# One copy a step earlier, the ranks' products three steps later, two VectorE stages swapped in an attention and mixture-of-experts kernel

## The chip, the core and the metric

The kernel runs on one core of a Trainium2 chip. The metric is the device time of one execution in microseconds (us); lower is better. Five engines work from queues of their own, in order: TensorE (PE, its weight loads PEld), VectorE (DVE), ScalarE (ACT), GpSimd (POOL) and SyncE (SP), which issues most transfers. They meet only through semaphores.

## The reference

One transformer layer over x of shape (4, 1024, 128), 4096 tokens. Attention with 16 heads of size 8 and a relative position bias, then a mixture of 64 experts (8 chosen per token out of 4 of 8 groups, at most 128 tokens per expert) beside a shared expert:

```python
xn = layernorm(x) * ln_g + ln_b                      # x itself normalised first
q, k, v = split(xn @ w_qkv + b_qkv)
attn = softmax(q @ k.T * scale + rel_bias)
x = x + layernorm((attn @ v) @ w_out + b_out)
h = layernorm(x)
scores = sigmoid(h @ gate_weight.T)
sfc = scores + e_bias                                # choose 4 groups by their two best, then 8 experts
topk_w = 2.5 * scores[topk] / sum(scores[topk])
# each token goes to its 8 experts, in the order of arrival, the 129th and later dropped
out = sum_k topk_w[k] * (silu(h @ w1[e].T) * (h @ w3[e].T)) @ w2[e].T
shared = (silu(h @ shared_gate.T) * (h @ shared_up.T)) @ shared_down.T
x = x + layernorm(out + shared)
```

## The kernel before

Tokens are taken in 8 chunks of 512 (4 tiles of 128). `project_tokens` makes queries, keys and values; `attend_and_route` does the attention and, interleaved with it, the routing of the chunks already attended; `run_experts` and `finish` do the rest. The change is in `attend_and_route` alone.

**Units and steps.** The attention has 32 units (`ALL_UNITS`), each half a sequence of queries (512) by 4 heads; 4 units make a chunk. A unit has 32 steps: at step j the scores of one head and one tile of keys are multiplied (`scores_t`, L1646), and ScalarE takes their exponential out of the bank (L1550). The scores go through a ring of three PSUM banks (`st_bank`), which other small products use too: `ring_places` writes out the order of all users, and a bank is reused when the copy three places before has freed it. At steps 7, 11, ... 35 four exponentials are multiplied with the values (`times_values`, L1655) into `pv_bank`, so the last group of a unit (step 35) is issued at step 3 of the next unit, behind that step's scores; the first group of that next unit, at step 7, overwrites the bank. In between ScalarE copies it out: `out_copy` (L1485), at step `J_UOUT`, waits for all eight groups. From `unit_out` SyncE moves the sums on.

**Row maxima.** For the softmax shift TensorE also multiplies row scores, a pair at every even step (`row_scores`, L307), and VectorE takes their maximum (`row_max`, L318). There are two buffers: a pair waits for the maximum two pairs before it. The shift of a unit is turned by TensorE at step 19 (23 in the first two units).

**Routing.** In the four units behind a chunk its routing is spread over the steps by hand, in two tables: `EVEN`, and `TIGHT` for the last four units. A place is (unit in the chunk, step); for GpSimd (unit, tile of 4 steps). In unit 3 VectorE finds the eight best and marks them, GpSimd makes `chosen` (L1382), TensorE multiplies it to `ranks` (`ranks`, L1698 to L1701), ScalarE copies these (`copy_ranks`, L1528), GpSimd makes the sort keys (`slots`, L1392 on), VectorE finds the largest (`largest_keys`, `slot_keys`, L1073, L1078), and GpSimd scatters rows to the experts' table (`scatter`, L1411), 32 per chunk, one per tile with a delay of about two units.

**The last chunk.** Behind the attention its routing runs by pairs of tiles on VectorE: `choose_pair`, then two `shared_h` (the products of the shared expert, L1084 and L1086), then `pair_slots`, which makes the pair's keys. TensorE interleaves the ranks (`tile_rank`) with the shared expert's matmuls. GpSimd meanwhile scatters what is left of the chunk before, and then the last chunk, and only when all have landed are the experts' rows loaded (L193).

Of the kernel before, what the change touches and what calls it, by code (L numbers as in the profile page):

```python
# [327 lines left out]
def project_tokens(nc, x, ln_g, ln_b, w_qkv, b_qkv, w_rel_rows, q_table, k_table, ident_in, ident,  # L328
# [322 lines left out]
P_SLOTS = 16  # L651

PV_AFTER = (7, 11, 15, 19, 23, 27, 31, 35)
J_UOUT, J_BO = 4, 10
BO_UNIT = 2


# [1 line left out]


EVEN = {
    "ring": {"y": (0, 28), "xf": (2, 3), "logits": (2, 6), "ranks": (3, 14)},
    "norm_y": ((1, 9), (1, 11), (1, 13), (1, 15)), "norm_xf": ((1, 27), (1, 29), (1, 31), (2, 1)),
    "recip": (0, 14), "stats_y": ((1, 0), (1, 2)), "moments_y": (1, 4), "stats_x1": ((1, 18), (1, 20)), "moments_x1": (1, 22),
    "gate": ((2, 8), (2, 10), (2, 12), (2, 14)), "top1": (2, 18), "is_top": (2, 20), "count": (2, 22), "second": (2, 24),
    "gsum": (2, 26), "same": (2, 28), "above": (2, 30), "grank": (3, 2), "best": ((3, 4), (3, 6)), "mark": ((3, 8), (3, 10)),
    "sum": (3, 14), "quotient": (3, 16), "weights": (3, 18), "keys": ((3, 22), (3, 24)),
    "normalise": (0, 6), "out_norm": (1, 1), "residual": (1, 4), "res_norm": (1, 6), "gate_one": (2, 1), "biased": (2, 4), "tops": (2, 5),
    "alone": (2, 6), "order": (2, 7), "keep": (3, 0), "choose": (3, 2), "slots": (3, 4),
}  # L670
TIGHT = {
    "ring": {"y": (0, 28), "xf": (1, 28), "logits": (1, 31), "ranks": (3, 4)},
    "norm_y": ((1, 9), (1, 10), (1, 11), (1, 12)), "norm_xf": ((1, 23), (1, 24), (1, 25), (1, 26)),
    "recip": (0, 14), "stats_y": ((1, 0), (1, 2)), "moments_y": (1, 4), "stats_x1": ((1, 16), (1, 18)), "moments_x1": (1, 18),
    "gate": ((2, 6),) * PER, "top1": (2, 10), "is_top": (2, 10), "count": (2, 12), "second": (2, 16),
# [60 lines left out]
def attend_and_route(nc, q_image, k_image, v_columns, bias_q_image, bias_k_image, consts, later, x_in, stacks, rows_of, w13, w2_t, table, results):  # L736
# [6 lines left out]
    with ExitStack() as ctx:  # L743
# [21 lines left out]
        y = sb("y", [P, PER, DIM])  # L765
# [27 lines left out]
        keys = sb("keys", [P, PER * TOPK])  # L793
# [58 lines left out]
        def put_shift(sp, n):  # L852
            _, half, g = unit_of(n)
            sp.wait_ge(bank_free, after(place["shift", n]))
            for side in range(SIDES):
                for p in range(SHIFT_ROWS):
                    r, first = SHIFT_AT[side] + p, (p * SIDES + side) * SIDE_HEADS * PER
                    sp.dma_start(q_stack[g][r:r + 1, half, SIDE_HEADS * side:SIDE_HEADS * (side + 1)].rearrange("o h i -> o (h i)"),
                                 shiftT[first:first + SIDE_HEADS * PER, :]).then_inc(shift_in, 16)
# [6 lines left out]
        def _(sp):  # L866
# [23 lines left out]
            for n in range(ALL_UNITS):  # L890
# [8 lines left out]
                if n >= UNITS - GROUPS + 1 and (half == 1 and g >= 1 and b < B - 1 or half == 0 and g == 0 and b > 0):  # L899
                    done_b, _, done_g = unit_of(n - 1)  # L900
                    if done_b == 0 and done_g == 0:
                        for a in range(2):
                            sp.wait_ge(stacks.q_stored[a], 16 * CHUNKS // 2)
                            sp.wait_ge(stacks.k_stored[a], 32 * CHUNKS // 2)
                            sp.wait_ge(stacks.v_stored[a], 16 * CHUNKS // 2)
                    sp.wait_ge(bank_ready, after(place["step", n * STEPS - 1]))
                    sp.wait_ge(pv_done, n * TILES_T)
                    load_group(sp, stacks, q_image, k_image, v_columns, done_b + 1, done_g)
# [33 lines left out]
        def _(dve):  # L942
# [137 lines left out]
            def shared_h(c):  # L1080
                dve.wait_ge(s_sig_done, c + 1)
                if c >= 2:
                    dve.wait_ge(s_down, c - 1)
                V.tensor_tensor(s_h[c % 2], s_pair[c % 2][:, 0:CHUNK], s_sig[c % 2], ALU.mult).then_inc(s_half, 1)  # L1084
                dve.wait_ge(s_half, c + 1)
                V.tensor_tensor(s_h[c % 2], s_pair[c % 2][:, CHUNK:2 * CHUNK], s_h[c % 2], ALU.mult).then_inc(s_h_done, 1)  # L1086
# [59 lines left out]
            def then(ins):  # L1146

                nonlocal steps
                steps += 1
                ins.then_inc(dve_step, 1)  # L1150
                dve.wait_ge(dve_step, steps)
# [65 lines left out]
            def pair_slots(v):  # L1217

                mine, of8 = slice(PAIR * v, PAIR * (v + 1)), slice(PAIR * v * TOPK, PAIR * (v + 1) * TOPK)
                by_tile = lambda a: a.rearrange("p (o d) -> p o d", o=1).to_broadcast([P, PAIR, E])  # L1220
                dve.wait_ge(tile_ranks, PAIR * (v + 1))
                then(V.tensor_scalar(key[:, mine, :], ranks_sb[:, mine, :], float(CAP), float(2 * SLOT_ROWS), ALU.is_ge, ALU.mult))
                then(V.tensor_tensor(key[:, mine, :], key[:, mine, :], ranks_sb[:, mine, :], ALU.add))
                then(V.tensor_tensor(key[:, mine, :], key[:, mine, :], by_tile(k["slot_base"][:]), ALU.add))
                then(V.tensor_tensor(key[:, mine, :], key[:, mine, :], chosen[:, mine, :], ALU.mult))
                for t in range(PAIR * v, PAIR * (v + 1)):
                    ins = V.max(keys[:, t * TOPK:(t + 1) * TOPK], key[:, t, :])
                then(ins)
                V.tensor_scalar(keys_i[LAST % 2][:, of8], keys[:, of8], -1.0, None, ALU.add).then_inc(tile_keys, 1)
# [11 lines left out]
            residual_moments()  # L1241
            for v in range(PER // PAIR):
                choose_pair(v)
                shared_h(2 + 2 * v)
                shared_h(3 + 2 * v)
                pair_slots(v)
            shared_h(6)
            shared_h(7)

# [375 lines left out]
        def _(pe):  # L1625
# [12 lines left out]
            def scores_t(s):  # L1638
                n, j = s // STEPS, s % STEPS
                _, half, g = unit_of(n)  # L1640
                tile, h = j // HG, j % HG
                own = slice(0, STACK_ROWS[h // SIDE_HEADS])
                if j == 0:
                    pe.wait_ge(shift_in, (n + 1) * PUT)
                at = place["step", s]
                M(bank(at)[:], k_stack[g][own, tile // PER, h, tile % PER * P:(tile % PER + 1) * P],  # L1646
                  q_stack[g][own, half, h, :], start=True, stop=True).then_inc(bank_ready, 1)
# [569 lines left out]
```

## Time and profile before

| | us |
|---|---|
| median of 3 runs | 1079.69 (1079.29 to 1082.32) |
| the profiled execution | 1079.77 |
| its span, first to last instruction | 1077.6 |

| engine | busy us | share of the span |
|---|---|---|
| PE | 881.5 | 82% |
| DVE | 814.2 | 76% |
| ACT | 687.1 | 64% |
| POOL | 559.9 | 52% |

The shares are means over stages that differ: up to 85 us the projections, to 840 the attention with the routing, to 925 the routing of the last chunk, then experts and sum. A wait in a listing belongs to the engine whose idle time it ends, and counts only where that engine is the one that the others wait for. TensorE's granted clock is a share of its full 2.4 GHz.

### The profile page before, as it was taken

The numbers are of one execution on the slowest core, as the hardware profiler recorded it, in microseconds if no ns is written. First come the engines' busy times: TensorE is split into PE (matmuls) and PEld (weight loads), VectorE is DVE, ScalarE is ACT, GpSimd is POOL, SyncE is SP. The second block draws the span as 40 slices with busy tenths as digits, with TensorE's granted clock in tenths as the row PEclk, the third lists the DMA queues.
The fourth block names the chain that finished last, engine by engine and source line by source line (L and its number), as shares of the span: only waits on it lengthen the run. The fifth ranks groups of instructions, "written<-read, shape, count | busy, mean of one in ns | idle before, by whom it ended". The sixth has DMA issues, their size and how long they took to land. (4 is left out here: it accounts for less than half of the span.)

```text
span 1077.6 us, 16455 instructions
## 1 busy us (share of the span) xinstructions
PE 881.5 (82%) x5114; PEld 280.8 (26%) x5190; DVE 814.2 (76%) x1335; ACT 687.1 (64%) x1416; POOL 559.9 (52%) x730
## 2 busy tenths in 40 slices
PE   6647899999999999999999999999997553376375
PEld 3311222222222222222222222222221232264132
DVE  5797888889988988999898899899882262143057
ACT  5714777787788778778877877877787321163013
POOL 6780120023454745555474555646458777277735
PEclk9866999999999999999999999999999876586589
DMA  4894333011233231123322212100024000440197
GB/s 132 262 257 91 85 90 94 14 40 40 68 87 136 96 96 44 42 50 95 110 83 93 44 40 50 41 6 5 16 84 161 16 2 4 135 120 24 45 402 274
DMA packets 110717, 96.35 MB, mean 89 GB/s; under 512 B 51486, under 2 KB 86592, under 8 KB 109222
## 3 DMA queue, kind: packets, MB, share of 16 engines
q1 hardware_dynamic: 93382, 88.12, 27.2%
q0 software_dynamic: 14336, 4.25, 1.8%
q10 hardware_dynamic: 2912, 2.93, 1.3%
q8 instruction: 41, 0.67, 0.3%
q14 instruction: 46, 0.38, 0.1%
HBM read 49.36 MB, written 65.24 MB: 106 GB/s over the span
## 5 line engine op out<-in xcount | busy, mean ns | idle before, releaser
L318 DVE TENSOR_REDUCE half_max<-s_pair 128x2 f32<-128x1024 f32 x512 | 605.9, 1215 | 69.3 <-PE s_pair L307 65.5
L1550 ACT ACTIVATE probs<-st_bank 128x512 f32<-128x512 f32 x1024 | 541.8, 603 | 157.5 <-PE st_bank L1646 155.5
L1411 POOL DMA_INDIRECT table<-rows,keys_i x256 | 256.4, 1002 | 137.9 <-issue 67.6
L1646 PE MATMUL st_bank<-q_stack,k_stacks 98*128 98x512 bf16 (+1 forms) x948 | 297.9, 387 | 13.6 <-ACT probs L1550 10.1
L1655 PE MATMUL pv_bank<-probs,values 128*9 128x512 f32 x2048 | 268.9, 595 | 8.2 <-ACT unit_out L1485 4.2
L307 PE MATMUL s_pair<-k_stacks,q_stack 64*128 64x512 bf16 x1024 | 202.9, 396 | 22.4 <-DVE half_max L318 17.2
L307 PEld LDWEIGHTS s_pair<-k_stacks,q_stack 64*128 64x128 bf16 x1024 | 49.1, 93 | 340.8 <-DVE half_max L318 179.6
L1646 PEld LDWEIGHTS st_bank<-q_stack,k_stacks 98*128 98x128 bf16 (+1 forms) x1024 | 76.8, 97 | 161.1 <-issue 80.5
L1864 POOL DMA_INDIRECT results<-out,ids x64 | 62.4, 975 | 37.0 <-ACT out L1926 21.7
L1300 POOL CAST shift<-minus_max 128x16 bf16<-128x16 f32 x32 | 6.5, 203 | 106.2 <-DVE minus_max L324 106.2
L1881 DVE SCALAR_TENSOR_TENSOR behind<-probs,const_behind 128x256 f32<-128x256 f32 (+15 forms) x16 | 4.8, 299 | 65.3 <-PEq L743 30.2
L2113 ACT ACTIVATE const_xfT<-const_xfT,lessE,rstdE 128x128 f32<-128x128 f32 x32 | 13.4, 483 | 58.2 <-POOL lessE L2106 58.2
L1655 PEld LDWEIGHTS pv_bank<-probs,values 128*9 128x9 f32 x2048 | 31.9, 88 | 62.4 <-issue 53.2
L1951 PE MATMUL s_pair<-const_ident,probs 128*128 128x128 f32 x64 | 14.0, 357 | 28.9 <-PEq L743 28.9
L1926 ACT ACTIVATE out<-psY,w_cur 128x128 f32<-128x128 f32 x64 | 18.3, 368 | 23.6 <-PE psY L1973 23.3
L1911 ACT COPY xeT<-s_pair 128x512 f32<-128x512 f32 x16 | 9.4, 587 | 35.4 <-PE s_pair L1951 35.4
L1973 PE MATMUL psY<-k_stacks,h 64*128 64x128 f32 x128 | 15.0, 368 | 18.7 <-DVE h L1899 18.7
L2068 DVE TENSOR_TENSOR probs<-probs 128x1024 f32<-128x1024 f32 (+1 forms) x5 | 5.0, 997 | 33.0 <-PEq L1803 33.0
L1349 POOL TENSOR_SCALAR scores<-scores 128x256 f32<-128x256 f32 x7 | 6.1, 866 | 33.1 <-ACT scores L1521 33.1
L1478 ACT CAST shiftT<-st_bank 32x128 bf16<-32x128 f32 x32 | 7.9, 246 | 24.0 <-PE st_bank L1666 24.0
L1316 POOL TENSOR_TENSOR att<-sums_t,recip_t 128x512 f32<-128x512 f32 x7 | 8.9, 1272 | 26.2 <-DMA recip_t<-packed 26.2
L1991 PE MATMUL psY<-const_shared,const_ident 128*128 128x512 f32 x8 | 6.1, 910 | 18.3 <-DMA results<-out,ids 18.3
(271 smaller groups left out, 895.6 us busy)
## 6 DMA issues: line engine op xcount, KB each, us to landing
results<-zeros SPq DMA_DIRECT2D x8, 2048.0 KB, 7.4
table<-blank SPq DMA_DIRECT2D x8, 772.0 KB, 6.0
probs<-table SPq DMA_DIRECT2D x16, 386.0 KB, 3.4
q_stack<-q_image SPq DMA_DIRECT2D x96, 64.0 KB, 2.6
k_stacks<-k_image SPq DMA_DIRECT2D x96, 64.0 KB, 2.8
k_image<-k_piece SPq DMA_DIRECT2D x16, 256.0 KB, 3.2
table<-rows,keys_i POOLq DMA_INDIRECT x256
k_stacks<-results SPq DMA_DIRECT2D x2, 2048.0 KB, 17.2
```

Of the source, the lines that this page charges most:

```text
L307: mm = nc.tensor.matmul(stacks.s_pair[slot % S_SLOTS][:, side * CHUNK:(side + 1) * CHUNK], stacks.q[g][own, half, head, tile * P:(tile + 1 ...
L318: nc.vector.tensor_reduce(halves[:, h:HG:SIDE_HEADS, tile, half], stacks.s_pair[slot % S_SLOTS][:].rearrange("p (s k) -> p s k", s=SIDES), ...
L1411: pool.indirect_dma_start(out=table, out_offset=bass.IndirectOffsetOnAxis(ap=keys_i[c % 2][:, pick:pick + 1], axis=0), in_=rows[c % 2][:, ...
L1550: A.activation(probs[:, s % P_SLOTS, :], st_bank[at % ST_BANKS][:], ACT.Exp).then_inc(bank_free, 1)
L1646: M(bank(at)[:], k_stack[g][own, tile // PER, h, tile % PER * P:(tile % PER + 1) * P], q_stack[g][own, half, h, :], start=True, stop=True) ...
L1655: mm = M(pv_bank[PART * h:PART * h + VW, :], values[:, n % GROUPS, tile, VW * h:VW * (h + 1)], probs[:, (s + h) % P_SLOTS, :], start=(tile ...
L1864: pool.indirect_dma_start(out=results, out_offset=bass.IndirectOffsetOnAxis(ap=ids[a][:, q:q + 1], axis=0), in_=out[a][:, q, :], in_offset ...
L1911: A.copy(xeT[r % 2][:], psX[r % 2]).then_inc(xeT_ready, 1)
L1926: A.activation(out[r % OUT_DEEP][:, q, :], psY[r % 2][q % 2][:, q // 2 * P:(q // 2 + 1) * P], ACT.Copy, scale=w_cur[r % OUT_DEEP][:, q:q + ...
L1951: mm = nc.tensor.transpose(psX[a][:, q * P:(q + 1) * P], xe[r % DEEP][:, q, 0:DIM], ident[:])
L1973: mm = M(psY[a][q % 2][:, m * P:(m + 1) * P], h[a][half:half + F, m * P:(m + 1) * P], down_w[r][half:half + F, m * DIM:(m + 1) * DIM], sta ...
L2113: ins = nc.scalar.activation(whole[:, t, :], whole[:, t, :], ACT.Identity, scale=rstd[:, t:t + 1], bias=less[:, t:t + 1])
```

## The change

Four edits. `J_UOUT` goes from 4 to 3: `out_copy` stands behind the exponential of step 3. The ring place `ranks` goes from (3, 14) to (3, 17) in `EVEN` and from (3, 4) to (3, 8) in `TIGHT`, and with it the products on TensorE and their copy on ScalarE. The place `keys` in `EVEN` goes from steps 22 and 24 to 24 and 26. For the last chunk `pair_slots` goes ahead of the two `shared_h`.

```diff
-J_UOUT, J_BO = 4, 10
+J_UOUT, J_BO = 3, 10
...
 EVEN = {
-    "ring": {"y": (0, 28), "xf": (2, 3), "logits": (2, 6), "ranks": (3, 14)},
+    "ring": {"y": (0, 28), "xf": (2, 3), "logits": (2, 6), "ranks": (3, 17)},
...
-    "sum": (3, 14), "quotient": (3, 16), "weights": (3, 18), "keys": ((3, 22), (3, 24)),
+    "sum": (3, 14), "quotient": (3, 16), "weights": (3, 18), "keys": ((3, 24), (3, 26)),
...
 TIGHT = {
-    "ring": {"y": (0, 28), "xf": (1, 28), "logits": (1, 31), "ranks": (3, 4)},
+    "ring": {"y": (0, 28), "xf": (1, 28), "logits": (1, 31), "ranks": (3, 8)},
...
                 choose_pair(v)
+                pair_slots(v)
                 shared_h(2 + 2 * v)
                 shared_h(3 + 2 * v)
-                pair_slots(v)
```

On ScalarE, at the start of a unit (here the second; L1550 are the exponentials of its steps, out of the three ring banks, L1485 the copy of the sums):

```order
 L1550 ACTIVATE probs<-st_bank0 128x512
 L1550 ACTIVATE probs<-st_bank1 128x512
-L1550 ACTIVATE probs<-st_bank2 128x512
-L1485 COPY unit_out<-pv_bank 128x512
+L1485 COPY unit_out<-pv_bank 128x512
+L1550 ACTIVATE probs<-st_bank2 128x512
```

The copy has passed the exponential of step 4.

On TensorE, around the ranks' products of the first routed chunk, steps 13 to 18 of unit 7 (L1646 scores, L1655 value products, L307 row products, L1698 on the ranks):

```order
 L1646 MATMUL st_bank<-q_stack,k_stacks 128x512 x2
 L307 MATMUL s_pair<-k_stacks,q_stack 128x512 x2
-L1646 MATMUL st_bank<-q_stack,k_stacks 128x512
+L1646 MATMUL st_bank<-q_stack,k_stacks 128x512 x2
+L1655 MATMUL pv_bank<-probs,values 9x512 x4
+L307 MATMUL s_pair<-k_stacks,q_stack 128x512 x2
+L1646 MATMUL st_bank<-q_stack,k_stacks 128x512 x2
 L1698 MATMUL st_bank<-chosen,before 128x64
 L1701 MATMUL st_bank<-sofar,ones 128x64
```

Three scores, a group of value products and a pair of row products that stood behind the ranks now stand ahead of them.

On VectorE, in the last chunk, behind the choice for the first two tiles (L1214 its last operation, L1084 and L1086 the shared expert's products, L1222 to L1229 the keys):

```order
 L1214 SCALAR_TENSOR_TENSOR rows1<-chosen,rows1 128x2x64
-L1084 TENSOR_TENSOR probs<-s_pair0,probs 128x512
-L1086 TENSOR_TENSOR probs<-s_pair0,probs 128x512
-L1084 TENSOR_TENSOR probs<-s_pair1,probs 128x512
-L1086 TENSOR_TENSOR probs<-s_pair1,probs 128x512
 L1222 TENSOR_SCALAR key<-ranks_sb 128x128
...
 L1229 TENSOR_SCALAR keys_i1<-keys 128x16
+L1084 TENSOR_TENSOR probs<-s_pair0,probs 128x512
+L1086 TENSOR_TENSOR probs<-s_pair0,probs 128x512
+L1084 TENSOR_TENSOR probs<-s_pair1,probs 128x512
+L1086 TENSOR_TENSOR probs<-s_pair1,probs 128x512
```

The keys have passed four products of the shared expert.

## Rows read from the trace of the kernel before

**Rows 1.** Busy time by stretch: us, then each engine (x instructions), PEclk, DMA share, GB/s.

```profile
138.00:806.00 668.00, 635.46 (x3851) 160.55 (x3921) 606.14 (x823) 524.15 (x1056) 316.67 (x445) 1.00 0.23 63
...
840.00:925.00 85.00, 34.54 (x135) 22.07 (x131) 31.91 (x109) 16.83 (x39) 62.68 (x69) 0.71 0.05 7
925.00:1078.00 153.00, 91.43 (x548) 59.50 (x548) 61.97 (x200) 46.68 (x128) 87.15 (x105) 0.75 0.51 176
```

**Rows 2.** Waits of TensorE, 85 to 841: who waited for whom, total us, times, longest.

```profile
PE st_bank L1646 <- ACT probs L1550: 10.1, 54, 0.5
PE s_pair L307 <- DVE half_max L318: 9.0, 24, 0.9
PE st_bank L1698 <- POOL chosen L1382: 8.1, 7, 2.1
...
PE pv_bank L1655 <- ACT unit_out L1485: 4.2, 24, 0.2
```

**Rows 3.** Timeline of units 8 to 9: start, us, engine, operation [idle before <- releaser].

```profile
304.33 2.06 ACT L1550 ACTIVATE probs<-st_bank 128x512 f32<-128x512 f32 x4 [0.63 <-PE st_bank L1646]
...
305.30 1.05 PE L1655 MATMUL pv_bank<-probs,values 128*9 128x512 f32 x8
...
307.03 0.60 ACT L1550 ACTIVATE probs<-st_bank 128x512 f32<-128x512 f32 x1 [0.64 <-PE st_bank L1646]
...
307.52 0.58 ACT L1485 COPY unit_out<-pv_bank 128x512 f32<-128x512 f32 x1
307.69 0.38 PE L1646 MATMUL st_bank<-q_stack,k_stacks 128*128 128x512 bf16 x1 [0.16 <-ACT probs L1550]
...
308.24 1.04 PE L1655 MATMUL pv_bank<-probs,values 128*9 128x512 f32 x8 [0.17 <-ACT unit_out L1485]
```

**Rows 4.** Timeline, end of the last unit: value products and their copy.

```profile
837.95 2.19 PE L1655 MATMUL pv_bank<-probs,values 128*9 128x512 f32 x16
...
840.21 0.59 ACT L1485 COPY unit_out<-pv_bank 128x512 f32<-128x512 f32 x1 [1.17 <-PE pv_bank L1655]
```

**Rows 5.** Timeline of units 13 to 14, where xf is turned at step 3.

```profile
423.69 0.58 ACT L1485 COPY unit_out<-pv_bank 128x512 f32<-128x512 f32 x1
...
424.85 0.38 PE L1646 MATMUL st_bank<-q_stack,k_stacks 128*128 128x512 bf16 x1
...
425.16 1.04 PE L1655 MATMUL pv_bank<-probs,values 128*9 128x512 f32 x8
```

**Rows 6.** Timeline of TensorE, unit 15, around the ranks' products.

```profile
453.16 0.39 PE L1646 MATMUL st_bank<-q_stack,k_stacks 128*128 128x512 bf16 x1
454.38 0.20 PE L1698 MATMUL st_bank<-chosen,before 128*128 128x64 bf16 x1 [0.83 <-POOL chosen L1382]
...
454.80 0.38 PE L1646 MATMUL st_bank<-q_stack,k_stacks 128*128 128x512 bf16 x1
...
459.93 0.39 PE L307 MATMUL s_pair<-k_stacks,q_stack 64*128 64x512 bf16 x2
```

**Rows 7.** Timeline of VectorE, units 14 and 15.

```profile
426.57 1.23 DVE L318 TENSOR_REDUCE half_max<-s_pair 128x2 f32<-128x1024 f32 x1 [1.33 <-PE s_pair L307]
...
456.01 0.31 DVE L1050 TENSOR_SCALAR wsum<-wsum 128x4 f32<-128x4 f32 x1
456.52 1.23 DVE L318 TENSOR_REDUCE half_max<-s_pair 128x2 f32<-128x1024 f32 x1 [0.20 <-PE s_pair L307]
...
458.50 1.21 DVE L318 TENSOR_REDUCE half_max<-s_pair 128x2 f32<-128x1024 f32 x1
```

**Rows 8.** Timeline of GpSimd: last wait, reading the ranks, first scatter of the last chunk.

```profile
806.31 0.87 POOL L1358 TENSOR_SCALAR masked<-is_top 128x256 f32<-128x256 f32 x1 [0.72 <-DVE is_top L992]
...
825.69 1.12 POOL L1392 TENSOR_SCALAR key<-ranks_sb 128x256 f32<-128x256 f32 x1
...
883.53 0.97 POOL L1411 DMA_INDIRECT table<-rows,keys_i  x1 [0.30 <-issue]
```

**Rows 9.** Timeline of VectorE: keys of the last chunk's first two tiles.

```profile
882.18 0.17 DVE L1229 TENSOR_SCALAR keys_i<-keys 128x16 uint32<-128x16 f32 x1
```

## The prediction, made before the changed kernel was run

> **What bounds the kernel.** I read four views: the busy times by stretch, the waits by engine, the timelines at the three places that the change touches, and GpSimd's timeline to its last wait. Times are in us.
>
> The busy times show three regimes [rows 1]. In the attention (138 to 806) TensorE works 635.5 of 668 at the full granted clock: it is the bound, and what it idles there is the most that a change of order can give. From 840 to 925 GpSimd works 62.7 of 85 (its scatters also have a fixed 0.30 between them), TensorE 34.5. From 925 on the experts run; the change does not touch them.
>
> The waits say what TensorE idles for in the attention [rows 2]: 10.1 for exponentials, 9.0 for VectorE's maxima, 8.1 for GpSimd's `chosen` ahead of the ranks' products (7 times, 2.1 the longest), 4.2 for `unit_out` ahead of the value products (24 times). The change aims at the last two.
>
> GpSimd's timeline says how much of a gain reaches the end. Its last real wait is at 806.31, for VectorE's `is_top`; after it its operations and scatters stand one behind the other until 925 [rows 1, 8]. So time won ahead of 806 brings the whole rest forward; time that TensorE wins after 806 only lets it wait earlier.
>
> **Part one: the copy of the value sums, one step earlier.** The copy of a unit's sums runs at step 4 of the next. In the boundary shown [rows 3] ScalarE's four exponentials of steps 0 to 3 end at 304.33 + 2.06 = 306.39; the last value products of the old unit end at 305.30 + 1.05 = 306.35. ScalarE then idles 0.64 until the scores of step 4 are there (307.03), starts the copy behind that exponential at 307.52, and ends it at 308.10. TensorE's next value products, which overwrite the bank, start at 308.24. They would follow the scores at 307.69 after 0.31 (424.85 to 425.16 where nothing holds them [rows 5]), so at 308.00: 0.24 lost.
>
> After the change the copy waits at step 3 for the value products. Queued behind it on ScalarE are the exponentials of step 4 on, and TensorE waits for these. The signal reaches ScalarE 0.07 after the products' end: 837.95 + 2.19 = 840.14, copy at 840.21 [rows 4]. So the copy starts at 306.42. ScalarE starts its instructions 0.49 apart (307.03, 307.52), so step 4 could start at 306.91, and its scores come at 307.03 anyway. The copy fits into ScalarE's idle time with 0.12 to spare, and the 0.24 goes. What is late next is nothing: the scores at 307.69 wait for step 4's exponential, which stays where it is. The transfers out of `unit_out` on SyncE's queue start 1.1 earlier, and their only reader is the sums' reciprocal, late in the unit.
>
> Of the 31 boundaries six hold the turning of xf at step 3. There the copy does not delay TensorE today: it ends at 424.27, the scores at 424.85 stand behind the logits, and the value products follow after the usual 0.31 [rows 5]. Nothing is won. Of the other 24 with a wait, 17 stand on the path: those into units 1 to 5, 8, 9, 12, 13, 16, 17, 20, 21, 24, 25, 28 and 29. Those into units 7, 11, 15, 19, 23 and 27 fall into a stretch that VectorE bounds (below), and the one into unit 30 comes after the maxima that lead to GpSimd's wait at 806.31. 17 x 0.24 = 4.1. Bounds: 0, if the copy only trades places, to 24 x 0.24 = 5.8.
>
> The Trainium skill, in Perfetto Trace Analysis, section Tensor Engine Instruction, speaks against this fit: a matmul's end in a trace is worked out from its size, and its semaphore is sent only when PSUM has acknowledged the last byte. The 0.07 of rows 4 holds that delay already, as far as one copy can show it; were the signal late by the 0.12 as well, the sum of this part would stay 4.1, and beyond that it falls.
>
> **Part two: the ranks' products three steps later.** In units 7, 11, ... 27, TensorE reaches the ranks' products after the scores of step 14 (453.16 + 0.31 = 453.47) and starts them at 454.38: 0.91 lost; the products themselves take 0.42 (to 454.80) and stay [rows 6]. At step 17 they are asked for some 2 later, when `chosen` is long there. So the wait goes, and VectorE is late next: from 426.57 to past 464 it runs without a pause, but for two small ones, one of them 0.20 at 456.52, where it waits for the row products behind the ranks [rows 7]. TensorE may be no more than two pairs of row products ahead of it. Before the ranks VectorE's times do not change, so `chosen` comes when it came and the 0.24 at this unit's boundary goes under in it. After them VectorE can start its next maximum 0.20 earlier, at 456.32, the end of the operation at 456.01. The maximum that began at 458.50 then ends at 458.50 + 1.21 - 0.20 = 459.51, and with 0.07 for the signal TensorE's row products, which stood at 459.93, start at 459.58. That is 0.35 won, not 0.91. Six units: 2.1. Bounds: 0, if VectorE takes it all, and 6 x (0.91 + 0.24) = 6.9, if it takes nothing.
>
> The copy of the ranks (ScalarE) moves with them and the bank that it frees is now the one that turns the next shift at step 19; it comes two exponentials before. The keys on VectorE move from steps 22 and 24 to 24 and 26, about 1 later; the scatters that need them stand some 3 later in GpSimd's queue. Both at nothing; if the cover were gone, the shift's turn would lose up to a copy, 0.42 x 6. In the last chunk the ranks move from step 4 to 8 of unit 31, behind 806. The wait of 2.1 there goes and buys nothing, since `chosen` is GpSimd's own; GpSimd reads the copied ranks at 825.69 [rows 8], and four steps take at most 2.70 (2.94 between the value products of rows 3, less 0.24), and the 2.1 of waiting is theirs to use. Nothing either way.
>
> **Part three: the first keys ahead of the shared products.** VectorE's work is the same, in another order. It now waits for the ranks' copy ahead of the shared products; queued behind are these, and TensorE's shared projections behind them. The keys of the first two tiles are there at 882.35 [rows 9]; the first scatter that needs them starts at 883.53, with the same 0.30 behind its predecessor as all the others [rows 8]. GpSimd did not wait, so 1.8 to 2.7 earlier keys give 0. The shared products come 1.8 later and end long ahead of 925. 0; bounds: a loss needs them 20 later, a gain would need a wait that is not there.
>
> **The sum.** 4.1 + 2.1 = 6.2. The profiled execution took 1079.77 (0.08 over the median shown): 1079.77 - 6.2 = 1073.6.
>
> **Rivals.**
> Only the copies pay: VectorE's stretch swallows the ranks. For: it is busy without a gap there. Against: the 0.20 that it waits. 1079.77 - 4.1 = 1075.7.
> The ranks pay in full, because VectorE's lag of two pairs suffices. For: TensorE waits only 9.0 for maxima today. Against: rows 7. 1079.77 - 4.1 - 6.9 = 1068.8.
> The change does not do what it says: the gain of the attention is not handed on, because GpSimd's chain to 925 has another start than 806, or the experts give it back. For: GpSimd bounds the last third. Against: it waited 0.72 at 806.31. 1079.8, give or take 1.
> The slower side: ScalarE's queue. If the signal of the value products comes later than 0.19 after their drawn end (307.03 - 0.49 - 306.35), step 4's exponential is pushed back by the excess, and with it the scores at 307.69 and the value products. At 0.43 a boundary gains nothing; at 0.83 it loses 0.40, and 17 x 0.40 = 6.8, less 2.1 from the ranks: 1084.5. Against: 0.07.
>
> **How the numbers follow.** Forecast 0.55, only the copies 0.15, ranks in full 0.08, not handed on 0.13, slower 0.05; 0.04 for mixtures at the edge. A measurement of this kernel can tell 0.3% (3.2) from no change. Forecast, copies alone, full ranks are beyond that: with 0.01 of the mixtures, faster 0.79; not handed on and half of the mixtures: same 0.15; slower 0.06. The likeliest's own range is 1071.5 to 1075.5. The range goes from 1069.5, short of the full ranks, to 1078, short of no gain.
>
> **What the profile of the changed kernel would show.** The wait of the value products for `unit_out` falls from 4.2 to under 0.5, and ScalarE's copy stands in the idle time ahead of step 4. The wait for `chosen` falls from 8.1 to about 0, while the wait for maxima grows from 9.0 by some 3 to 5: that growth is VectorE taking back what the ranks gave; if it does not grow, the ranks pay in full. GpSimd's wait for `is_top` moves from 806.31 to about 800.1, and from there to the experts nothing changes length. The forecast fails if the waits go but 806.31 does not move, or if exponentials begin to wait behind the copy.

## The result, and the profile after

The changed kernel took 1067.53 us in the median of 4 runs (1065.3 to 1070.66), the kernel before 1079.49 (4 runs, 1079.07 to 1082.32): ratio 0.9891, 95% interval 0.9872 to 0.9911. That is 12.0 less, where 6.2 were forecast, and below the forecast range of 1069.5 to 1078. The profiled execution took 1070.66 with a span of 1068.5, so it is 9.1 shorter than the profiled one of before.

The waits of TensorE in the changed kernel, 85 to 841 (total us, times, longest), answer to [rows 2]:

```profile
PE s_pair L307 <- DVE half_max L318: 11.6, 37, 0.9
PE st_bank L1646 <- ACT probs L1550: 10.0, 51, 0.5
PE st_bank L1672 <- DVE att L1157: 7.7, 1, 7.7
PE st_bank L1666 <- ACT probs L1550: 3.2, 16, 0.4
```

The waits for `chosen` (8.1) and for `unit_out` (4.2) are gone, and that for VectorE's maxima rose by 2.6. The single 7.7 for `att` is no new wait: it stands behind the attention, at 839.26, and the kernel before has the same one of 7.60 at 851.38, just outside this window.

The boundary from unit 8 to 9, ScalarE's timeline of the changed kernel (start, us, operation, idle before):

```profile
301.81 2.06 ACT L1550 ACTIVATE probs<-st_bank 128x512 f32<-128x512 f32 x4 [0.63 <-PE st_bank L1646]
303.89 0.58 ACT L1485 COPY unit_out<-pv_bank 128x512 f32<-128x512 f32 x1
304.51 2.06 ACT L1550 ACTIVATE probs<-st_bank 128x512 f32<-128x512 f32 x4
```

and TensorE's:

```profile
302.78 1.05 PE L1655 MATMUL pv_bank<-probs,values 128*9 128x512 f32 x8
...
305.17 0.38 PE L1646 MATMUL st_bank<-q_stack,k_stacks 128*128 128x512 bf16 x1 [0.16 <-ACT probs L1550]
305.48 1.05 PE L1655 MATMUL pv_bank<-probs,values 128*9 128x512 f32 x8
```

The copy starts 0.06 behind the value products' end (302.78 + 1.05 = 303.83), fits ahead of step 4's exponential, and the next value products follow the scores after 0.31 instead of 0.55 [rows 3].

TensorE around the ranks' products of unit 15 answers to [rows 6]:

```profile
450.52 0.39 PE L307 MATMUL s_pair<-k_stacks,q_stack 64*128 64x512 bf16 x2
450.85 0.61 PE L1646 MATMUL st_bank<-q_stack,k_stacks 98*128 98x512 bf16 x2
451.29 0.20 PE L1698 MATMUL st_bank<-chosen,before 128*128 128x64 bf16 x1
...
454.89 0.39 PE L307 MATMUL s_pair<-k_stacks,q_stack 64*128 64x512 bf16 x2 [0.16 <-DVE half_max L318]
```

No idle time stands ahead of the ranks. The row products at 454.89 are those that stood at 459.93.

GpSimd's timeline [rows 8], its last wait and the first scatter of the last chunk:

```profile
796.17 0.87 POOL L1358 TENSOR_SCALAR masked<-is_top 128x256 f32<-128x256 f32 x1 [0.72 <-DVE is_top L992]
...
873.77 0.97 POOL L1411 DMA_INDIRECT table<-rows,keys_i  x1 [0.30 <-issue]
```

The wait moved by 10.14 (forecast 6.2). From it to that scatter it was 77.22 and is 77.60. Busy times by stretch [rows 1]:

```profile
138.00:796.00 658.00, 633.45 (x3851) 159.24 (x3911) 602.04 (x822) 525.80 (x1055) 316.38 (x445) 1.00 0.23 63
830.00:916.00 86.00, 34.42 (x127) 22.14 (x125) 31.93 (x109) 16.13 (x38) 62.97 (x69) 0.68 0.05 7
916.00:1068.00 152.00, 89.19 (x548) 57.36 (x548) 61.96 (x200) 46.58 (x128) 86.95 (x105) 0.76 0.52 177
```

The attention is 10 shorter with the same work in it; TensorE now idles 24.5 of 658.

**A ledger.** To add such differences up I take, from each trace, the starts of the groups of value products (L1655, one every four steps). The distance from one to the next is 2.70 where nothing intervenes; what is over it is a stall or another product in the ring. A unit with ranks thus counts its ranks' products (0.42) and its shift's turn (0.27 where nothing waits), and these stay. Summed by place, from the first group to unit 30's:

| us over 2.70 | ranks (6 units) | boundaries (24) | y (7 units) | first group | first group to unit 30 | first group to `is_top` |
|---|---|---|---|---|---|---|
| before | 11.72 | 5.85 | 8.96 | 0.44 | 704.17 | 710.00 |
| after | 8.33 | 0.00 | 8.64 | 0.00 | 694.11 | 700.18 |

The four differences are 3.39 + 5.85 + 0.32 + 0.44 = 10.00, and the stretch to unit 30 is 10.06 shorter. y and the first group moved by chance: over the fourteen traces of this study y lay between 8.01 and 9.96 and the first group between 0 and 0.50, without regard to the edits. What the change did is thus the first two, 9.2 to unit 30, and 0.24 less, 9.0, to `is_top`, since the boundary into unit 30 lies behind the maxima that lead there. Where an expectation gives the moment of `is_top`, it is meant for a head like that of before, 96.32 to the first group; I compare the distance from that group, so that 802.2 reads as 705.9.

### The profile page after: what moved, and what is told of

It is laid out like the page before. It is cut to its first block and busy times, and to the rows that moved or that the text cites. A ratio compares the mean times of both kernels' runs of the same rounds, so it can differ in the third digit from the quotient of the medians.

```text
span 1068.5 us, 16455 instructions
## 1 busy us (share of the span) xinstructions
PE 878.4 (82%) x5114; PEld 278.6 (26%) x5190; DVE 811.2 (76%) x1335; ACT 689.2 (65%) x1416; POOL 559.6 (52%) x730
## 5 line engine op out<-in xcount | busy, mean ns | idle before, releaser
L1550 ACT ACTIVATE probs<-st_bank 128x512 f32<-128x512 f32 x1024 | 538.8, 601 | 147.4 <-PE st_bank L1646 142.6
L1646 PE MATMUL st_bank<-q_stack,k_stacks 98*128 98x512 bf16 (+1 forms) x948 | 297.6, 387 | 14.5 <-ACT probs L1550 10.0
L1655 PE MATMUL pv_bank<-probs,values 128*9 128x512 f32 x2048 | 268.6, 595 | 3.6 <-ACT probs L1550 0.6
L307 PE MATMUL s_pair<-k_stacks,q_stack 64*128 64x512 bf16 x1024 | 203.6, 397 | 24.8 <-DVE half_max L318 19.2
L307 PEld LDWEIGHTS s_pair<-k_stacks,q_stack 64*128 64x128 bf16 x1024 | 49.3, 93 | 341.4 <-DVE half_max L318 196.9
L1646 PEld LDWEIGHTS st_bank<-q_stack,k_stacks 98*128 98x128 bf16 (+1 forms) x1024 | 75.9, 97 | 159.9 <-issue 73.2
L1655 PEld LDWEIGHTS pv_bank<-probs,values 128*9 128x9 f32 x2048 | 31.4, 89 | 60.5 <-issue 43.6
```

The lines of the kernel that those rows point to most:

```text
L307: mm = nc.tensor.matmul(stacks.s_pair[slot % S_SLOTS][:, side * CHUNK:(side + 1) * CHUNK], stacks.q[g][own, half, head, tile * P:(tile + 1 ...
L1550: A.activation(probs[:, s % P_SLOTS, :], st_bank[at % ST_BANKS][:], ACT.Exp).then_inc(bank_free, 1)
L1655: mm = M(pv_bank[PART * h:PART * h + VW, :], values[:, n % GROUPS, tile, VW * h:VW * (h + 1)], probs[:, (s + h) % P_SLOTS, :], start=(tile ...
```

## The experiments

The experiments were measured in three groups, the kernel before in each of them: its medians were 1079.21 (the first four runs below), 1078.67 (the next four) and 1078.72 (the last four). Ledger entries are those of the table above.

**The copies alone.**

```diff
-J_UOUT, J_BO = 4, 10
+J_UOUT, J_BO = 3, 10
```

> Only the copy of the value sums is moved to behind the fourth exponential; ranks, keys and the last chunk's VectorE order are those of before. Theory A (the prediction's part one): the gap of 0.24 before the first value products of a unit goes in 24 boundaries, but the seven boundaries that lie in VectorE's full stretch or behind GpSimd's last wait bring nothing, so the last is_top that GpSimd waits for comes at 806.3 - 4.1 = 802.2 and the time falls by 4.1. Theory B (the after trace read as a plain sum): every boundary carries, 24 x 0.24 = 5.8, is_top at 800.5 and the time falls by 5.8; the remainder, 10.1 - 5.8 = 4.3, is then the ranks'. The stalls in the six units with ranks products stay at about 2.0 each under both (A: 2.2, because what the boundary gives comes back there).

Measured: 1072.72, ratio 0.994 (0.9922 to 0.9959). To `is_top` 705.72, that is 4.28 less: theory A (the first group is 0.44 shorter here and y 0.44 longer, which cancel). All 24 gaps are 0.00, but the ranks' units grew from 11.72 to 13.08: each took back 0.23 of the 0.24, as the prediction said of boundaries that go under in VectorE's stretch. The median alone, 6.5 lower (4.4 to 8.4 by its interval), would rather have spoken for theory B; the ranks' units decide against it.

**The ranks' products and the keys alone.**

```diff
-"ranks": (3, 14)   "keys": ((3, 22), (3, 24))   TIGHT "ranks": (3, 4)
+"ranks": (3, 17)   "keys": ((3, 24), (3, 26))   TIGHT "ranks": (3, 8)
```

> Only the ranks' products and the keys are moved; the copy of the value sums stands again behind the fifth exponential and the last chunk's VectorE order is that of before. Theory A (the prediction's part two): VectorE is full from the reading of the normalised rows to past the keys, so a unit with ranks gives 0.35 and the six 2.1; is_top at 804.2. Theory B: in the after trace a unit with ranks lost 0.62 of its stalls and took up the 0.24 of the boundary ahead of it, 0.85 in all; if that is the ranks' doing alone, five such units and 0.5 in unit 7 give 4.7, is_top at 801.6. Theory C: the two parts need one another (0.62 each without the boundary): 3.4, is_top at 802.9.

Measured: 1073.26, ratio 0.9947 (0.993 to 0.9963). To `is_top` 704.71; without the first group's 0.44, which is chance, 4.85 less: theory B. The ranks' units fell from 11.72 to 6.85: 0.87 or 0.88 in each of five units (1.99 to 1.11 in unit 15) and 0.48 in unit 7. So 4.87 where part two had 2.1. Of this and the 4.28 almost nothing is lost when both are made: 9.15 together, against the ledger's 9.0 to `is_top`.

**The change without its last part, and the change once more.**

```diff
                 choose_pair(v)
-                pair_slots(v)
                 shared_h(2 + 2 * v)
                 shared_h(3 + 2 * v)
+                pair_slots(v)
```

> The change without its last part: in the last chunk the two shared-expert products stand ahead of the first keys again. Theory A (the prediction's part three): GpSimd didn't wait for those keys, so the time stays within 0.5 of the changed kernel's, and the first scatter of the last chunk starts as far behind is_top as before (883.53 - 806.31 = 77.2). Theory B: part three is the place of the gain of about 2 us that the time shows beyond the 10.1 at is_top: the time is 2 longer than the changed kernel's.

> The changed kernel once more, as the measure for the other three. Its runs so far lay between 1065.3 and 1070.7. Theory A: the profiled run with 1070.66 was at the slow end because TensorE's granted clock fell at other moments in the experts' stage; is_top lies at 796.2 again, and what follows it differs by up to 5 us with the granted clock of the stage behind 925. Theory B: the spread comes from the attention stage: then is_top moves with the time of the run.

Measured: without the last part 1069.32, ratio 0.9918 (0.9896 to 0.994); the changed kernel 1068.67, 0.9905 (0.9883 to 0.9927). The 0.65 between these medians is less than either kernel's own spread, so the traces have to tell. From `is_top` to the first scatter of the last chunk it is 77.61 with the old order and 77.60 with the new: part three is worth nothing, theory A. The first keys are there 2.6 earlier behind `is_top` with the new order (73.64 against 76.25), and nobody waits for them:

```profile
869.81 0.17 DVE L1229 TENSOR_SCALAR keys_i<-keys 128x16 uint32<-128x16 f32 x1
```

(VectorE's timeline of the changed kernel, to be read beside [rows 9] and the scatter at 873.77 above.) The repetition has `is_top` 699.70 behind the first group, 0.5 from the first trace, so theory A of the repetition holds for the attention. Of the spread between runs it blamed the stage behind 925 alone, which is half of it: see the last paragraph of this section.

**The ranks moved, the keys left.**

```diff
 "ranks": (3, 17)
-"keys": ((3, 24), (3, 26))
+"keys": ((3, 22), (3, 24))
```

(against the kernel with ranks and keys alone.)

> Only the ranks' products are moved by three steps (by four in the last chunk); the keys stay at steps 22 and 24, the copy of the value sums and the last chunk's order are those of before. From the run with ranks and keys moved: GpSimd would have key ready at 459.7, and VectorE would come to the keys behind the maxima that end at 459.1. Theory A (moved keys are a needed half of part two): VectorE stands about 0.65 for key in each of five units and a unit gives 0.2 instead of 0.87; from the first value products to is_top 704.7 + 3.3 = 708.0. Theory B (VectorE has the slack to wait): as with the keys moved, 704.7.

Measured: 1077.93, ratio 0.999 (0.9973 to 1.0006), to `is_top` 709.84. The ranks' units have 11.78, as before the change: all of part two is gone, more than theory A's two thirds. VectorE's timeline in unit 15 shows why:

```profile
459.51 2.34 DVE L318 TENSOR_REDUCE half_max<-s_pair 128x2 f32<-128x1024 f32 x2
462.39 0.35 DVE L1073 MAX8 keys<-key 128x8 f32<-128x64 f32 x2 [0.54 <-POOL key L1395]
462.66 1.21 DVE L318 TENSOR_REDUCE half_max<-s_pair 128x2 f32<-128x1024 f32 x1
```

VectorE stands 0.54 for `key`, and the next maximum stands behind it: it starts 462.66 - 459.51 = 3.15 behind the start of the pair ahead of it. With the keys moved as well, this maximum follows the pair at once, at 459.07 behind 456.81, so 2.26. The difference is 0.89: the wait, and the first keys themselves, which there come one maximum later. TensorE's row products then stand for a maximum:

```profile
465.53 0.39 PE L307 MATMUL s_pair<-k_stacks,q_stack 64*128 64x512 bf16 x2 [0.68 <-DVE half_max L318]
```

**The keys alone.**

```diff
-"keys": ((3, 22), (3, 24))
+"keys": ((3, 24), (3, 26))
```

> Only the keys are moved by two steps, all else is as before. In the run with ranks and keys, 0.28 of a unit's 0.87 appears only behind the keys, where TensorE no longer makes VectorE wait. Theory A: this belongs to the ranks; the keys alone change nothing, 709.98 from the first value products to is_top within 0.3. Theory B: it is the keys' order behind two more maxima; 5 x 0.28 = 1.4 less, 708.6.

Measured: 1077.96, ratio 0.9989 (0.9971 to 1.0007), to `is_top` 709.77: theory A. The keys' place gives nothing by itself, and the ranks' place gives nothing without it.

**The copy one step later instead.**

```diff
-J_UOUT, J_BO = 4, 10
+J_UOUT, J_BO = 5, 10
```

> The copy of the value sums one exponential later than before (behind the sixth), the opposite of part one. Theory A (TensorE's first value products of a unit wait for the end of this copy): exponentials start 0.49 and 0.86 apart, so the gap of 0.24 grows by 0.49 to 0.73 or more in 24 boundaries; VectorE's stretch takes up seven of them again: 17 x 0.49 = 8.3 later at is_top, and the time up by at least that. Theory B (the gap is not the copy's): the gap stays 0.24 and the time is that of before.

Measured: 1089.15, ratio 1.0103 (1.007 to 1.0136), to `is_top` 717.92, 7.9 more, or 8.4 without the first group's 0.44 (forecast of theory A 8.3). TensorE's timeline at the boundary into unit 9:

```profile
310.70 1.04 PE L1655 MATMUL pv_bank<-probs,values 128*9 128x512 f32 x8 [0.67 <-ACT unit_out L1485]
```

The gap is 0.73 or 0.74 in all 24 boundaries, which is 11.8 more; the ranks' units fell by 2.96, 0.5 in each of five, 0.41 in unit 7. So the term of part one is confirmed from both sides, and that VectorE's stretch takes what a boundary ahead of it gives, and gives what it loses.

**GpSimd's scatter ahead of its split, in the kernel before.**

```diff
+early = t == SPLIT and n % GROUPS == 3 and n + 1 < ALL_UNITS
+for pick in scatters_at(n, t) if early else ():
+    (the wait and the scatter, as below)
 if t == SPLIT and n + 1 < ALL_UNITS:
     split_shift(n + 1)
...
-for pick in scatters_at(n, t):
+for pick in () if early else scatters_at(n, t):
```

> The kernel before, with one order on GpSimd changed: in the fourth unit of a chunk, tile 3's scatter is issued ahead of the split of the shift instead of behind it, so that no indirect DMA begins 0.32 ahead of VectorE's quotients. Theory A: the quotients took 0.71 instead of 0.43 in five units because of the scatter that GpSimd was issuing; now they take 0.43 (or up to 0.62 if they meet GpSimd's split instead) and a ranks unit loses up to 0.28, five of them 1.4: 708.6 from the first value products to is_top. Theory B: the 0.71 comes from elsewhere (ScalarE's exponentials lie beside it as well); it stays 0.71 and 709.98 stays.

Measured: 1081.05, ratio 1.0018 (1.0 to 1.0036), to `is_top` 712.09. The quotients (L1059) took 0.42 in the five units, so theory A has the cause right: its all-unit rows (count, ns min/median/max, first and last start) are, in the kernel before,

```profile
L1059 DVE SCALAR_TENSOR_TENSOR rows<-picked,wrec x7: 427/712/716, 270.6 to 823.9; 128x256 f32<-128x256 f32 x7
```

and here

```profile
L1059 DVE SCALAR_TENSOR_TENSOR rows<-picked,wrec x7: 424/425/604, 267.5 to 823.3; 128x256 f32<-128x256 f32 x7
```

But theory A's 1.4 did not come: the ranks' units grew by 1.64. In VectorE's timeline of unit 15

```profile
454.31 1.23 DVE L318 TENSOR_REDUCE half_max<-s_pair 128x2 f32<-128x1024 f32 x1 [0.20 <-PE s_pair L307]
...
455.65 0.42 DVE L1059 SCALAR_TENSOR_TENSOR rows<-picked,wrec 128x256 f32<-128x256 f32 x1
455.99 1.22 DVE L318 TENSOR_REDUCE half_max<-s_pair 128x2 f32<-128x1024 f32 x1
457.13 0.41 DVE L1066 SCALAR_TENSOR_TENSOR rows<-chosen,rows 128x256 f32<-128x256 bf16 x1
```

the maximum behind the quotients starts 1.68 behind the one before it, where it was 1.98 (456.52 to 458.50). But the edit has a price of its own. The split of the shift now ends at 456.15, and TensorE's turn of the shift, which needs it, starts 0.06 behind that. TensorE's rows of the turn, in the kernel before and here:

```profile
458.07 0.22 PE L1666 MATMUL st_bank<-ident,shift 128*32 128x128 bf16 x1 [0.19 <-ACT probs L1550]
```

```profile
456.21 0.23 PE L1671 MATMUL st_bank<-ident,shift 128*32 128x128 bf16 x1 [0.54 <-ACT probs L1555]
```

It stands 0.54 instead of 0.19, which is 0.35 a unit, about the 0.33 by which each of the five units grew; over all units these waits rose from 4.3 to 6.1. (The listing names an exponential as the releaser; by the times it is the split.) So the run shows what lengthened the quotients, but not what shorter quotients are worth: that is hidden under the later turn. In the kernel before they could hardly have been worth anything, since TensorE's row products behind them, at 459.93 [rows 6], stood without idle time and waited for no maximum.

**Other places for the ranks, in the changed kernel.**

```diff
-"ranks": (3, 17)
+"ranks": (3, 15)          # first run
+"ranks": (3, 16)          # second
+"ranks": (3, 20)          # third, with "keys": ((3, 28), (3, 30))
```

> The changed kernel with the ranks' products one step later than before (step 15) instead of three; keys as in the changed kernel. A step lasts about 0.68 (2.70 for four), and the ranks at step 14 waited 0.91 for chosen. Theory A (a unit's gain is the wait that goes, and what VectorE does earlier behind it): about 0.2 of the wait stays, VectorE's maximum behind the ranks still waits a little, and five units lose 0.2 to 0.3 each against the changed kernel: 701.1 from the first value products to is_top, against 699.9. Theory B (the place behind a step's row products matters, not the wait): an odd step as such is as good as 17; 699.9.

> The changed kernel with the ranks' products two steps later than before (step 16), keys as in the changed kernel. Theory A: at step 16 chosen has been there for 0.4, so no wait is left and the time is that of the changed kernel, 699.9 from the first value products to is_top. Theory B (only later places free VectorE, because its maxima need the row products of step 16 ahead of the ranks): it loses 0.43 in five units, 702.

> The changed kernel with the ranks three steps later still (step 20), and the keys at steps 28 and 30. Theory A: nothing waits for them, no wait is left to win, 699.9 from the first value products to is_top, and the scatters, which come to need the keys at once, move by up to 2 without anybody waiting. Theory B: VectorE's stretch is what is left (1.36 of stalls in a ranks unit), and it gets shorter when the keys leave it: up to 0.5 in five units, 697.4. Theory C: GpSimd stands for the keys and its next split of the shift comes late: slower by 5 x 1 or more.

Measured: 1067.26 (ratio 0.9889, 0.9856 to 0.9922), 1070.99 (0.9931, 0.991 to 0.9952) and 1068.9 (0.9911, 0.9876 to 0.9946); to `is_top` 700.34, 700.69 and 700.33. In unit 15 the ledger has 1.36, 1.36 and 1.48, against 1.36 at step 17. So from step 15 to 17 the place does not count, since the wait is gone, and at step 20 there is nothing left to win. Theory A missed at step 15, where it had 0.2 to 0.3 of loss in a unit. TensorE's timeline there shows what it left out:

```profile
447.93 1.05 PE L1655 MATMUL pv_bank<-probs,values 128*9 128x512 f32 x8
448.91 0.20 PE L1698 MATMUL st_bank<-chosen,before 128*128 128x64 bf16 x1
```

Between steps 14 and 15 stand the value products, 0.98 long; the place is some 1.66 later, not 0.68. That the runs at step 16 are 2 to 4 slower than those at 15 and 20 is not explained by the attention, which is theirs to 0.4. Their granted clock, as a mean over the whole program, was 0.923, against 0.927 and 0.926; whether that is the cause is not shown.

**The last unit's ranks back at step 4.**

```diff
-TIGHT "ranks": (3, 8)
+TIGHT "ranks": (3, 4)
```

> The changed kernel with the ranks of the last four units back at step 4. Theory A (the prediction): the wait of 2.1 for chosen comes back in unit 31, behind GpSimd's last wait, and buys or costs nothing: 699.9 from the first value products to is_top and 271.5 from there to the end. Theory B: TensorE's 2.3 there were part of the gain, because ScalarE's and TensorE's work behind 841 starts that much earlier: 2 longer behind is_top.

Measured: 1067.55, ratio 0.9899 (0.9867 to 0.993), `is_top` 700.20 behind the first group, and 269.73 from there to the end. The wait for `chosen` came back once with 0.9 and cost nothing: theory A in its main point, though the 269.73 missed the 271.5, for a reason that lies with the experts (next paragraph).

**Where runs of one kernel differ.** Two places in the fourteen traces differ whatever the kernel. One is the head: the first value products start between 93.05 (copies alone) and 97.04 (ranks at step 16). In the kernel before, at 96.32, TensorE's waits from 60 to 98 hold

```profile
PE st_bank L1646 <- DMA q_stack<-shiftT: 2.8, 1, 2.8
```

and in the trace of the copies alone this wait is absent. The other is the experts' stage, 72.0 to 72.4 long in twelve traces and 70.3 and 70.4 in two. In the windows of that stage the granted clock (third number from the end, a share of 2.4 GHz, a mean of stretches at 1.2 and 2.4) was, before and then with the last ranks at step 4,

```profile
931.40:1003.40 72.00, 50.43 (x448) 39.04 (x448) 25.76 (x96) 33.29 (x96) 46.85 (x48) 0.71 0.31 86
```

```profile
919.90:990.20 70.30, 45.69 (x448) 35.14 (x448) 25.76 (x96) 33.27 (x96) 46.72 (x48) 0.82 0.32 88
```

Together they can move a run by over 5. What shortens the experts' stage stays open: in the trace of the moved scatter the clock was 0.78 there, and the stage took 72.1 like the others.

## Why the prediction was wrong, point by point

**Part one was right, size and all.** Forecast 4.1; the copies alone gave 4.28, with all 24 gaps at zero. The boundaries into the ranks' units went under as said: the units took back 0.23 each. Nothing came late behind the copy. The rival of ScalarE's queue fell: the copy started 0.06 behind the value products' drawn end, and step 4's exponential still starts 0.68 behind that end (307.03 - 306.35 before, 304.51 - 303.83 after).

**Part two failed in one sentence of its sum:** that VectorE, behind the ranks, "can start its next maximum 0.20 earlier" with the rest of its row unmoved, so that the row products of 459.93 come at 459.58, "0.35 won". They were won 0.90: they stood at 454.89 in the changed kernel, 5.04 earlier, where VectorE's stretch ahead of the ranks ran 4.14 earlier. The term was 0.87 a unit by the run with ranks and keys alone, not 0.35, and 4.87 in all, not 2.1. VectorE's rows in the changed kernel show where it came from:

```profile
451.42 0.41 DVE L1048 TENSOR_REDUCE wsum<-picked 128x4 f32<-128x256 f32 x1
451.86 0.31 DVE L1050 TENSOR_SCALAR wsum<-wsum 128x4 f32<-128x4 f32 x1
451.94 1.22 DVE L318 TENSOR_REDUCE half_max<-s_pair 128x2 f32<-128x1024 f32 x1
453.07 0.17 DVE L1056 RECIPROCAL wrec<-wsum 128x4 f32<-128x4 f32 x1
453.27 0.43 DVE L1059 SCALAR_TENSOR_TENSOR rows<-picked,wrec 128x256 f32<-128x256 f32 x1
453.62 1.22 DVE L318 TENSOR_REDUCE half_max<-s_pair 128x2 f32<-128x1024 f32 x1
454.75 0.57 DVE L1066 SCALAR_TENSOR_TENSOR rows<-chosen,rows 128x256 f32<-128x256 bf16 x1
```

against two more rows of the kernel before, on the same engine, beside [rows 7]:

```profile
457.87 0.71 DVE L1059 SCALAR_TENSOR_TENSOR rows<-picked,wrec 128x256 f32<-128x256 f32 x1
...
459.63 0.41 DVE L1066 SCALAR_TENSOR_TENSOR rows<-chosen,rows 128x256 f32<-128x256 bf16 x1
```

- The maximum behind L1050 starts 0.08 after that operation's start (451.94 against 451.86), where it started 0.51 after it (456.52 against 456.01). That is 0.43: the 0.20 that the trace calls idle, and 0.23 of the short operation's own time, beside which the maximum can begin if its input is there. I took the drawn end at 456.32 for the earliest start.
- The quotients took 0.43 instead of 0.71: 0.30 at the next maximum. They had stood beside a scatter that GpSimd had begun 0.33 before them.
- The weights (L1066) took 0.57 instead of 0.41, which lost 0.15 at the maximum behind them.
- Behind the keys VectorE waits less for row products, and the maxima there come 0.28 earlier. Half of this is the shorter idle time of the two rows below, the other half a smaller wait two maxima ahead of them. -0.43 - 0.30 + 0.15 - 0.28 = -0.86, the 0.87 but for rounding.

```profile
470.32 2.36 DVE L318 TENSOR_REDUCE half_max<-s_pair 128x2 f32<-128x1024 f32 x2 [0.34 <-PE s_pair L307]
```

```profile
465.31 2.36 DVE L318 TENSOR_REDUCE half_max<-s_pair 128x2 f32<-128x1024 f32 x2 [0.21 <-PE s_pair L307]
```

The first two pieces are the ones that the sum missed. In the kernel before, the maximum begun at 458.50 ended at 459.71 and the row products of 459.93 did not wait for it; in the changed kernel it ends at 454.84 and they start 0.05 later, behind 0.16 of idle time. So they gain the 0.22 between 459.71 and 459.93, less that 0.05, and all that VectorE gains up to there: 0.17 + 0.43 + 0.30 = 0.90, where the prediction had 0.15 + 0.20 = 0.35. The second piece follows from the first: GpSimd keeps its distance to the stretch ahead (the scatter at 457.54 and at 453.39, 4.15 apart), so a VectorE that is 0.43 further on begins the quotients 0.12 ahead of the scatter. The last two pieces come behind that point and leave 0.87. I had bounded the term from 0 to 1.15 (0.91 + 0.24) and chosen 0.35; the value lay beyond the middle. The rival "ranks in full" (11.0) came nearer to what the two parts gave, 4.28 + 4.87 = 9.15, than the forecast's 6.2 did, though VectorE did not swallow nothing: it kept the 0.24 of the boundary, and the wait for maxima rose by 2.6 (forecast 3 to 5).

**The keys were priced at nothing, and rightly for themselves**, but they are what lets the ranks pay: left in place they take all of it. The prediction did not ask what the ranks' delay does to `key`, which GpSimd makes of them.

**Part three, the last unit's ranks, and the chain behind `is_top`** were right: 0 by two runs. From `is_top` to the last scatter of that chunk it was 117.03 and is 117.46. The rival "not handed on" fell.

**The rest of the miss is open.** The ledger gives 9.0 for the change, which from 1079.8 makes 1070.8 and would lie inside the forecast range; the medians give 12.0 and then 10.5. So the mis-sized part two is about 2.8 of the 5.8 that were missed in the first median, and 1.5 to 3 are not accounted for. That is no more than what the head and the experts' stage move by themselves, but the excess has the sign of the change in its parts too: 6.5 in the medians for the copies' 4.3, 6.0 for the ranks' 4.9, and 10.5 slower for the 8.4 of the copy one step later. From the first value products to the end, the two traces of the changed kernel are 8.8 and 9.9 shorter than that of before, so these executions do not show it there. Whether head or experts' stage differ on average between the kernels has not been shown.

## What to carry to other kernels

When a wait of the bounding engine goes and a second engine is full behind it, follow the second engine's rows instruction by instruction through to the place where the two meet again; the drawn idle time was here only the first of several pieces. Ask too who makes something of the moved result, and move its reader along: here the ranks' new place was worth 4.9 with the keys moved and nothing without. Once the wait was gone, steps 15, 16 and 17 were worth the same.

## What the runs showed of the hardware

A short VectorE operation of 0.31 on 4 columns hid most of its time under a maximum that was ready: the next start was 0.08 behind its own (451.86 to 451.94), not 0.31.

VectorE's two-input operations and GpSimd lengthened each other, and it was mostly the later starter that was held up. L1059 took 0.71 with an indirect DMA begun 0.33 earlier, 0.43 with one begun 0.12 later, and then that DMA took 1.19 instead of 1.00. L1066 took 0.57 beside a GpSimd operation (L1392) begun 0.15 earlier, and 0.41 where GpSimd's next one (L1393) began 0.14 later; that one then took 0.85 instead of 0.74. GpSimd's rows of the kernel before:

```profile
457.54 1.00 POOL L1411 DMA_INDIRECT table<-rows,keys_i  x1 [0.66 <-issue]
458.57 1.12 POOL L1392 TENSOR_SCALAR key<-ranks_sb 128x256 f32<-128x256 f32 x1
459.77 0.85 POOL L1393 TENSOR_TENSOR key<-key,ranks_sb 128x256 f32<-128x256 f32 x1
```

and of the changed kernel:

```profile
453.39 1.19 POOL L1411 DMA_INDIRECT table<-rows,keys_i  x1 [0.66 <-issue]
454.60 1.12 POOL L1392 TENSOR_SCALAR key<-ranks_sb 128x256 f32<-128x256 f32 x1
455.81 0.74 POOL L1393 TENSOR_TENSOR key<-key,ranks_sb 128x256 f32<-128x256 f32 x1
```

The Trainium skill, in SBUF — State Buffer, section Who interferes with whom, says that a VectorE instruction with two inputs in SBUF contends with a GpSimd instruction that reads SBUF, and that the order of issue decides who is held up. The traces agree for L1066 and the GpSimd operations L1392 and L1393, with the numbers above; L1059 and the indirect DMA show the like. The maxima, whose one input comes from PSUM, kept 1.16 to 1.23 throughout.
